# Reordering the copies, the set-up and the first steps of the masked attention in a fused transformer kernel on one core

### What does this kernel compute?

```python
x = x + rope_cross_attention(_layernorm(x), ctx, ...)          # stage a_
x = x + quantised_ffn(_layernorm(x), w_gate, w_up, w_down)     # stage b_
x = x + masked_cross_attention(_layernorm(x), ctx, mask, ...)  # stage c_
x = x + top1_experts(_layernorm(x), Wg, bg, We, be)            # stage d_

def _L0_ffn_ref(x, ...):
    xq = _act_fake_quant(x, clip_x[0])
    gate = einsum('bsh,ih->bsi', xq, fake_quant(w_gate))
    up = einsum('bsh,ih->bsi', xq, fake_quant(w_up))
    h = _act_fake_quant(silu(gate) * up, clip_down[0])
    return einsum('bsi,hi->bsh', h, fake_quant(w_down))

def _L1_xattn_ref(q, k, v, mask, ...):       # 16 heads of 32, 128 keys
    Q, K, V = split_heads(q @ Wq.T + bq), split_heads(k @ Wk.T + bk), split_heads(v @ Wv.T + bv)
    scores = einsum('bhqd,bhkd->bhqk', Q, K) / sqrt(32)
    scores = where(mask, 1e-09, scores)
    ctx = einsum('bhqk,bhkd->bhqd', softmax(scores), V)
    return merge_heads(ctx) @ Wo.T + bo
```

### What was edited?

Every engine's work stays the same in amount but for one operation that changes its engine; the rest is order:

- FFN: ScalarE's copy of a turned block comes after the Silu of its step.
- Masked attention, set-up: wo_lo is computed by VectorE instead of GpSimd; GpSimd adds the bias to four tiles instead of two before tile 0; ScalarE's Exp on a dummy value, which loads its table, comes after the queries, the router's weights and x_high; the statistics of tile 4 come ahead of tile 0.
- Tiles 0 and 1: VectorE finds all three maxima of tile 0 before anything else, and inverts, normalises and takes low parts in another order; ScalarE takes two groups of exponentials of tile 1 ahead of the second queries.
- gate_constants() moves from tile 1 to the end of tile 2.

```diff
--- before.py
+++ after.py
@@ -1305,14 +1305,14 @@
                     for n in range(CHUNKS):
                         for i in range(IT):
                             u = n * IT + i
-                            if i >= IT - KB and n + 1 < CHUNKS:
-                                take_turned(n + 1, i - (IT - KB))
                             act.wait_ge(gate_full, u + 1)
                             if u >= RING:
                                 act.wait_ge(up_used, u - RING + 1)
                             nc.scalar.activation(silu[:, u % RING, :], gate_ps[:, u % RING, :], ACT.Silu, scale=gate_scale[:, i:i + 1]).then_inc(silu_ready, 1)
                             if i < TPC and n + 1 < CHUNKS:
                                 scale_rows(n + 1, i)
+                            if i >= IT - KB and n + 1 < CHUNKS:
+                                take_turned(n + 1, i - (IT - KB))
                             if n == CHUNKS - 1 and 2 <= i < 2 + DOWN_GROUPS:
                                 take_down(i - 2)
 
@@ -1811,11 +1811,9 @@
 
                 for t in range(2 * NT):
                     deviation(t, t % 2)
-                pool.wait_ge(weight_hi, 2)
-                pool.wait_ge(weight_lo, 1)
-                nc.gpsimd.tensor_tensor(wo_lo[:], wo[:], wo_hi[:], ALU.subtract).then_inc(weight_lo, 1)
-                for t in range(NT):
+                for t in range(2 * NT):
                     add_bias(t)
+                deviation(2 * NT, 0)
 
                 def body(n, j, b, b_before, b_next):
                     for t, s in enumerate(plan(n)):
@@ -1825,11 +1823,9 @@
                             scale(tile, t, 0)
                             scale(tile, t, 1)
                         if first:
-                            deviation(2 * NT, 0)
+                            add_bias(2 * NT)
                             scale(tile, t, 2)
                             scale(tile, t, 3)
-                            for early in range(NT, 2 * NT + 1):
-                                add_bias(early)
                         if s["N"]:
                             deviation(tile + 2 * NT + 1, (t + 1) % 2)
                         if t < NT and not first:
@@ -1887,8 +1883,6 @@
                                          ACT.Identity, bias=bias[:, 1, g:g + 1]).then_inc(freed["act"], 1)
                 act.wait_ge(ld_wo, 16)
                 nc.scalar.copy(wo_hi[:], wo[:]).then_inc(weight_hi, 1)
-                act.wait_ge(half_ready, 1)
-                nc.scalar.activation(total[:, 1, 0:1], minus_half[:], ACT.Exp)
                 act.wait_ge(bias_ready, 1)
                 for m in range(KB):
                     queries(0, m, PRE_Q + m + 1, bank[(PRE_Q + m) % NB])
@@ -1896,6 +1890,9 @@
                 for t in range(NT):
                     x_high(NT + t, 1, t, PRE_T2 + t + 1, bank[(PRE_T2 + t) % NB])
 
+                act.wait_ge(half_ready, 1)
+                nc.scalar.activation(total[:, 1, 0:1], minus_half[:], ACT.Exp)
+
                 def body(n, j, b, b_before, b_next):
                     for t, s in enumerate(plan(n)):
                         tile = n * NT + t
@@ -1909,10 +1906,10 @@
                             for h in (0, 1):
                                 turned_probs(here(f"PT{h}").full, here(f"PT{h}").out, t, h)
                             queries(1 - j, 2 * t, here("Qa").full, here("Qa").out)
-                            exponentials(1, 1, 0)
+                            for h in (0, 1):
+                                exponentials(1, 1, h)
                             queries(1 - j, 2 * t + 1, here("Qb").full, here("Qb").out)
                             x_high(tile + 2 * NT, j, t, here("T").full, here("T").out)
-                            exponentials(1, 1, 1)
                             continue
                         second = isinstance(n, int) and tile == 1
                         if "PT2" in s:
@@ -1920,19 +1917,16 @@
                                 turned_probs(here(f"PT{h}").full, here(f"PT{h}").out, t - 1, h)
                         if t < NT and not second:
                             exponentials(tile, t, 0)
-                        if "Qa" in s and not second:
+                        if "Qa" in s:
                             queries(1 - j, 2 * t, here("Qa").full, here("Qa").out)
                         if "T" in s and not left(n):
                             x_high(tile + 2 * NT, j, t, here("T").full, here("T").out)
-                        if t < NT:
-                            exponentials(tile, t, 2 if second else 1)
-                        if second:
-                            queries(1 - j, 2 * t, here("Qa").full, here("Qa").out)
+                        if t < NT and not second:
+                            exponentials(tile, t, 1)
                         if "Qb" in s:
                             queries(1 - j, 2 * t + 1, here("Qb").full, here("Qb").out)
-                        if t < NT and not second:
+                        if t < NT:
                             exponentials(tile, t, 2)
-                        if t < NT:
                             exponentials(tile, t, 3)
                         if "T" in s and left(n):
                             x_high(tile + 2 * NT, j, t, here("T").full, here("T").out)
@@ -2051,6 +2045,9 @@
                 for tile in range(NT, 2 * NT):
                     norm_stats(tile, tile % 2)
                     norm_row(tile, tile % 2)
+                dve.wait_ge(weight_hi, 2)
+                nc.vector.tensor_tensor(wo_lo[:], wo[:], wo_hi[:], ALU.subtract).then_inc(weight_lo, 1)
+                norm_stats(2 * NT, 0)
                 head = ch.k
 
                 def add_values(b):
@@ -2061,40 +2058,34 @@
                 def first_step():
 
                     dve.wait_ge(ld_mask, 16)
-                    find_tops(0, 0, 0, 0)
-                    find_tops(0, 0, 0, 1)
-                    mask_scores(0, 0, 0, 2)
-                    invert(0, 0, 0)
-                    take_tops(2)
-                    invert(0, 0, 1)
+                    for i in range(TOPS):
+                        find_tops(0, 0, 0, i)
                     for tile in range(NT):
                         x_low(NT + tile, 1, tile, bank[(PRE_T2 + tile) % NB])
-                    norm_stats(2 * NT, 0)
+                    invert(0, 0, 0)
+                    invert(0, 0, 1)
+                    norm_row(2 * NT, 0)
+                    add_values(0)
+                    norm_stats(2 * NT + 1, 1)
+                    add_values(1)
                     invert(0, 0, 2)
-                    add_values(0)
                     invert(0, 0, 3)
-                    norm_row(2 * NT, 0)
-                    add_values(1)
                     for i in range(TOPS):
                         find_tops(1, 0, 1, i)
-                    x_low(2 * NT, 0, 0, use(0, 0, 0, "T").out)
-                    norm_stats(2 * NT + 1, 1)
+                    norm_row(2 * NT + 1, 1)
                     invert(1, 1, 0)
                     invert(1, 1, 1)
-                    norm_row(2 * NT + 1, 1)
+                    x_low(2 * NT, 0, 0, use(0, 0, 0, "T").out)
 
                 def body(n, j, b, b_before, b_next):
-                    in_front = not isinstance(n, int) or n >= 1
                     if left(n, 2):
-                        ch.base, ch.k = n * DVE_STEPS + head + (2 if in_front else 0), 0
+                        ch.base, ch.k = n * DVE_STEPS + head, 0
                     for t, s in enumerate(plan(n)):
                         tile = n * NT + t
                         if isinstance(n, int) and tile == 0:
                             first_step()
                             continue
                         second = isinstance(n, int) and tile == 1
-                        if second:
-                            gate_constants()
                         if isinstance(n, int) and n == LAST and t == NT:
                             dve.wait_ge(experts.out_full, 1)
                             gate_top(2)
@@ -2129,6 +2120,8 @@
                             x_low(tile + 2 * NT, j, t, use(n, j, t, "T").out)
                         if "W" in s:
                             attn_low(use(n, j, t, "W"), tile - 1)
+                        if isinstance(n, int) and n == 1 and t == 0:
+                            gate_constants()
                         if isinstance(n, int) and n == LAST and t < NT:
                             dve.wait_ge(bank_full, gate_use[t].full)
                             gate_top(t)
@@ -2138,7 +2131,7 @@
                         if isinstance(n, int) and n == LAST - 1 and t == NT - 1:
                             gate_aggregate(slice(TILES - 2 * TPC, TILES - TPC))
                             gate_deviations(0)
-                    assert not left(n, 3) or ch.k == DVE_STEPS + (0 if in_front else 2), ch.k
+                    assert not left(n, 3) or ch.k == DVE_STEPS, ch.k
 
                 def last_rows():
```

### What does the profiler show before the change?

One profiled execution on the slowest core, in us unless ns is written; L12 is line 12 of the kernel. 1 busy time (PEld: TensorE's weight loads), 2 busy tenths in 40 slices (PEclk: granted clock), 3 DMA queues, 4 the chain that ended last, 5 costly groups with the idle time before them and its releaser, 6 DMA issues. The chain is left out here.

```text
span 1490.8 us, 30422 instructions
## 1 busy us (share of the span) xinstructions
PE 1428.9 (96%) x10634; PEld 1072.7 (72%) x10634; DVE 1198.6 (80%) x2580; ACT 886.6 (59%) x2090; POOL 523.3 (35%) x507
## 2 busy tenths in 40 slices
PE   7999999999999999899998999999999989998996
PEld 5777777777777777644453467888888877776885
DVE  5778787887788765688878979999999986787775
ACT  2544444444444443666667848999999876773342
POOL 0122222222222222200003656655556654664333
PEclk9999999999999999999999999999999999999998
DMA  8511111110111102122305710000000025225541
GB/s 291 193 47 46 46 46 46 46 42 8 37 43 36 46 9 78 47 117 127 146 1 230 299 42 3 4 2 3 3 4 4 4 86 204 102 94 200 191 153 54
DMA packets 47810, 118.37 MB, mean 79 GB/s; under 512 B 9422, under 2 KB 15950, under 8 KB 46032
## 3 DMA queue, kind: packets, MB, share of 16 engines
q1 hardware_dynamic: 42016, 100.03, 18.8%
q0 software_dynamic: 5680, 16.85, 2.9%
HBM read 78.90 MB, written 39.80 MB: 80 GB/s over the span
## 5 line engine op out<-in xcount | busy, mean ns | idle before, releaser
L1866 ACT ACTIVATE c_probs<-c_score,c_minus_top 128x128 f32<-128x128 f32 x512 | 181.7, 382 | 27.8 <-DVE c_minus_top L2012 25.5
L1809 POOL TENSOR_TENSOR c_probs<-c_probs,c_recip 128x512 f32<-128x512 f32 x128 | 140.5, 1101 | 132.0 <-DVE c_recip L2022 128.1
L700 POOL TENSOR_TENSOR a_attn_lo_parts<-a_attn,a_attn_hi_parts 128x512 fp32r<-128x512 f32 x64 | 80.6, 1292 | 200.6 <-ACT a_attn_hi_parts L762 200.6
L758 ACT COPY a_attn<-a_pv_ps 128x512 f32<-128x512 f32 x64 | 36.7, 573 | 145.4 <-PE a_pv_ps L1068 145.4
L1483 POOL TENSOR_TENSOR xres<-xres,b_delta 128x512 f32<-128x512 f32 x24 | 48.3, 2028 | 205.2 <-DVE b_delta L1540 205.2
L1866 ACT ACTIVATION_READ_ACCUMULATOR c_probs<-c_score,c_minus_top 128x1 f32 x512 | 112.8, 220 | 0.0
L430 PE MATMUL a_bank<-a_x_hi_parts,a_wq_hi 128*128 128x256 f32 x512 | 106.5, 289 | 0.4 <-PEq L445 0.3
L696 POOL TENSOR_TENSOR a_x_lo_parts<-a_x_full,a_x_hi_parts 128x512 fp32r<-128x512 f32 x30 | 38.1, 1291 | 193.0 <-ACT a_x_hi_parts L733 193.0
L430 PE MATMUL a_bank<-a_x_lo_parts,a_wq_hi 128*128 128x256 f32 x512 | 102.5, 282 | 0.0
L430 PE MATMUL a_bank<-a_x_hi_parts,a_wq_lo 128*128 128x256 f32 x512 | 102.4, 281 | 0.0
L727 ACT ACTIVATE a_x_full<-a_bank,a_shift,a_gain 128x256 f32<-128x256 f32 x60 | 30.3, 556 | 119.4 <-PE a_bank L422 119.4
(11 more groups left out here) (358 smaller groups left out, 4283.8 us busy)
## 6 DMA issues: line engine op xcount, KB each, us to landing
hidden<-b_hidden SPq DMA_DIRECT2D x5, 2816.0 KB, 8.1
b_hidden<-hidden SPq DMA_DIRECT2D x5, 2816.0 KB, 10.3
xres<-in_x SPq DMA_DIRECT2D x8, 1024.0 KB, 14.2
d_we<-in_we SPq DMA_DIRECT2D x8, 1024.0 KB, 6.8
xres<-in_w_gate_up SPq DMA_DIRECT2D x7, 1024.0 KB, 5.4
d_got<-rows SPq DMA_DIRECT2D x20, 258.0 KB, 3.0
xres<-rows SPq DMA_DIRECT2D x19, 258.0 KB, 2.8
a_rot<-in_rot SPq DMA_DIRECT2D x16, 256.0 KB, 3.0
```

The lines of the kernel that those rows point to most:

```text
L700: nc.gpsimd.tensor_tensor(of_spread(attn_lo, g), of_spread(attn, g), of_spread(attn_hi, g), ALU.subtract).then_inc(attn_lo_ready, 1)
L1809: nc.gpsimd.tensor_tensor(part, part, recip[:, t % 2, heads].unsqueeze(2).to_broadcast([P, QUADS, KEYS]), ALU.mult).then_inc(scaled, 1)
L1866: last = nc.scalar.activation(probs[:, t, at, :], score_ps[:, h, g, :], ACT.Exp, bias=minus_top[:, h, g:g + 1], accum_out=total[:, t, at:a ...
```

### What were the times without the change?

| what | value |
| --- | --- |
| time, median of 3 | 1491.7 us (1490.89 to 1492.66) |
| the profiled execution | 1492.66 us, span in the trace 1490.8 us |
| busy over the span | PE 96%, DVE 80%, ACT 59%, PEld 72%, POOL 35% |
| 600 to 789 us (gate and up half of the FFN) | PE 181.99, DVE 152.62, ACT 121.22, POOL 10.85 us busy of 189.00 |
| 790 to 871 us (down half) | PE 77.66, DVE 73.09, ACT 59.09, POOL 48.02 us busy of 81.00 |
| 872 to 930 us (set-up and first tiles of the masked attention) | PE 51.71, DVE 49.93, ACT 43.81, POOL 32.17 us busy of 58.00 |
| 930 to 1000 us (steady tiles) | PE 69.71, DVE 64.66, ACT 64.60, POOL 42.54 us busy of 70.00 |
| granted TensorE clock, 872 to 1200 us | 1.00 |

### What was predicted before the run?

TensorE was taken as the limit in the FFN's gate and up half. The sum was 1491.7 + 4.6 (chunk boundaries) - 0.6 (masked attention's filling) = 1495.7 us, with a range of 1492.8 to 1497.8 us.

### What happened to the run time?

New time over old: 1.0057, so slower.

The changed kernel takes 1499.89 us (median; 1498.57 to 1502.16) against 1491.16 us for the kernel before (1490.55 to 1492.66). The ratio is 1.0057, with a 95% interval of 1.0045 to 1.0069: 8.7 us slower by the medians. The profiled execution has a span of 1498.9 us, against 1490.8 us before, so the two traces differ by 8.1 us.

A forecast was written before the change was run, and what follows sets the result against it.

The forecast's parts named there:

- The direction, slower: Whole kernel: the FFN loses more than the masked attention returns; chance 0.72 of being slower by over 0.2%.
- The fourth copy at the chunk boundary: FFN gate and up half: the next chunk's first matmul waits about 0.65 us at each of 7 boundaries, 4.6 us more.
- The filling of the masked attention: Set-up and first tiles of the masked attention: a net gain of 0.6 us, anything from -2.5 to +1.5 us.
- The scaling in tile 1: Masked attention, tile 1: earlier rows and earlier GpSimd scaling should shorten TensorE's 1.69 us wait.
- gate_constants(): the delay: Masked attention: gate_constants, mostly a 0.99 us cast, leaves tile 1 and delays VectorE in tile 2; not sized separately.
- The first maxima and the table load: Masked attention's filling: first maxima about 0.6 us earlier; the 1.28 us table load takes that back and a little more.
- Absorption: Nothing absorbs the FFN boundary loss, as TensorE alone sets the pace there; the masked attention's steady tiles stay unchanged.

### Why was the prediction wrong?

The direction, slower, was right; the size was 4.0 us by forecast (4.6 us lost in the FFN, 0.6 us gained in the masked attention) and 8.7 us by measurement. By the two traces, which differ by 8.1 us, it has three causes: ScalarE's late copies in the FFN cost 4.0 us, the filling of the masked attention cost 3.1 us instead of gaining 0.6 us, and stretches of half clock on TensorE at the start of two stages cost 2.9 us that the sum did not have. Together that is 10.0 us; 1.9 us came back elsewhere.

**The fourth copy at the chunk boundary: the mechanism held, the term was slightly too large.** I expected the next chunk's first matmul to wait for the copy behind the Silu, 0.65 us at each of 7 boundaries, 4.6 us. Measured: 0.56 us each, and 4.0 us over the gate half. The copy started 0.10 us before the trace has the Silu end, where I had set one strictly behind the other. Moving the first three copies and leaving the fourth gave 1491.43 us, a ratio of 1.0000 (0.9990 to 1.0009), so the fourth copy is all of it. This is the largest single cause of the slowdown. With the FFN part alone the kernel took 1497.89 us, a ratio of 1.0034 (1.0024 to 1.0044), of which 3.9 us are in the gate half and the rest goes with the clock below.

**The filling of the masked attention: this step failed, and in sign.** I expected a net gain of 0.6 us, and at worst a loss of 2.5 us, from earlier first maxima, earlier scaling by GpSimd in tile 1 and the move of gate_constants(). The scaling in tile 1 came as expected: TensorE's 1.69 us wait for it is gone, and the step from the scores of tile 1 to those of tile 2 went from 14.74 to 13.85 us. But I passed over what the new order does in tile 0: VectorE first finds all three maxima and takes two low parts, and only then inverts the first sums, 3.44 us after they were ready (0.98 us before the change). GpSimd waited 4.83 us for that, TensorE 2.01 us for GpSimd, and then TensorE's granted clock was 0.52 through the second tile's scores, which took 1.93 us instead of 1.17. The step from the scores of tile 0 to those of tile 1 grew from 10.48 to 13.12 us, and the whole stretch from tile 0 to tile 4 by 3.1 us. Putting these two inversions back returned 2.5 us of it, the half clock included. With gate_constants() back in tile 1 as well, and without the FFN part, the stretch is 0.54 us shorter than before (45.20 against 45.74 us) and the kernel takes 1490.83 us, a ratio of 0.9989 (0.9978 to 0.9999). That is close to the gain of my forecast, but only for the edits that remain when the two costly ones are out. With the whole of the masked attention's part and no FFN part it takes 1494.34 us, a ratio of 1.0015 (1.0006 to 1.0025), so a gain of 0.6 us is ruled out for the change as it stands.

**gate_constants(): the delay was foreseen but not sized.** I had it leave tile 1 and delay VectorE in tile 2, and took both into the net. From the scores of tile 2 to those of tile 4 the changed kernel takes 21.9 us instead of 20.5: 1.4 us. Of two variants that differ in its place and in the FFN part, the one with it in tile 2 takes 1.2 us longer from tile 3 to tile 4, and the same time from tile 1 to tile 2 (13.10 and 13.12 us). So moving it out of tile 1 gave nothing, and it cost 1.2 us where it went.

**The first maxima and the table load: wrong in detail.** I expected the first maxima 0.6 us earlier, as GpSimd no longer held VectorE, and the table load to take that back. They came later: masking starts 3.0 us after the scores' start instead of 2.0 us. I had counted the subtraction as gone, but it now takes VectorE's own time ahead of the maxima: 3.36 us, while the same shape for another weight took 2.29 us with GpSimd idle. GpSimd was adding the bias all the while, and needed 7.20 us for four additions, 1.8 us each, where one takes 1.28 us in the median of the kernel before. The table load ended before the first maximum was there and held up no exponential. With the two inversions back the first step is still 0.9 us longer than before, about what the maxima come later by; no run here takes that apart further. The Trainium skill says of this (SBUF — State Buffer, "Who interferes with whom") that VectorE and GpSimd share a pair of ports as an exclusive lock, and that a VectorE instruction with two SBUF inputs contends with a GpSimd instruction that reads SBUF. The trace agrees for the subtraction, whose two inputs lie in SBUF, in that both it and the additions got longer; which of them held the pair when, it doesn't show.

**TensorE's clock: missing from the sum.** In the trace of the changed kernel the granted clock is 0.50 between 795 and 798 us and again between 880 and 882 us, behind the starts of the down half and of the masked attention, where TensorE had idled 2.1 us and 1.8 us. Before, the first of these was shorter and the second absent. The down half and the set-up got 1.2 and 1.7 us longer, 2.9 us in all, and the work and these idle times are the same in both kernels. The kernel with the FFN part alone showed the same two losses (1.4 and 1.7 us), the one with the masked attention's part alone neither. A kernel whose gate half was made 4.3 us longer with extra matmuls and no gaps showed both again (1.1 and 1.7 us) and took 1497.47 us, a ratio of 1.0042 (1.0026 to 1.0059), 2 us more than its added matmuls by the middle of that interval, whose lower end leaves nothing over. So the gaps at the chunk boundaries aren't needed for it. That the later start of the stages brings it is the likely reading, not a shown one. It doesn't come in every execution: the changed kernel with the two inversions put back has the same FFN edit, and neither loss is in its trace; and the kernel before has executions at a clock of 0.987 to 0.989 too, 1492.0 to 1496.5 us long. The Trainium skill (TensorE: Matmul & The Clock Gate, "What's actually happening") says that the activity monitor behind the clock is free-running and isn't restarted by the kernel; these runs fit that, but no run here sets the phase by hand, so why one execution falls and another doesn't stays open.

**Absorption: nearly right.** I said that the steady tiles would neither absorb nor add. From the scores of tile 4 to those of tile 31 the changed kernel takes 282.8 us, 0.6 us less than before. The other two traces with the late gate_constants() have 282.8 us too, and those without it 283.1 to 283.4 us, so a little of the delay comes back there.

The sum by the two traces: 4.0 us for the fourth copies, 1.2 + 1.7 us for the low clock at two stage starts, 3.1 us for the filling of the masked attention, less 0.6 us in the steady tiles and less 1.3 us ahead of the changed code: 8.1 us. The last one is a difference between two executions ahead of everything that the change touches.

### What carries over to other kernels?

An operation that feeds the next chunk goes ahead of one that feeds only the current step when both wait on the same engine at the boundary, and here only the last of a series mattered: 0.56 us at each boundary, and nothing for the three before it. When the order of an in-order engine is changed, follow each small result (here a 0.17 us reciprocal) to whoever waits for it, in every tile of the filling; two of them, the first held back until 3.4 us after its sums were ready, cost 2.5 us with the half clock that followed. An operation that is taken off one engine costs its time on the other: here 3.36 us ahead of the first maxima. And where a stage starts behind an idle time of about 2 us on TensorE, allow for a microsecond or two either way, as the same code ran there at full clock in one execution and at half clock in another.

### What did the runs show of the hardware?

- A short idle time can be followed by half clock, or not. In tile 0 of the changed kernel TensorE waited 2.01 us and ran at 0.52 afterwards; with the masked attention's part alone it waited 2.02 us and ran at 0.50 until past 905 us, which cost 1.4 us more; in the kernel before, a wait of 1.69 us in tile 1 left the clock at 1.00. At the start of the masked attention TensorE idled 1.8 us in both kernels; before, the clock stayed at 1.00, and in the changed kernel it fell to 0.50.
- The granted clock over a run sorts the times of one kernel: in 25 executions that were taken together the kernel before took 1489.68 to 1492.25 us at 0.991 and 1492.03 to 1494.99 us at 0.988 to 0.990.
- VectorE and GpSimd slow each other on SBUF operands: 1.50 us instead of 0.55 us for a normalisation, 3.36 instead of 2.29 us for a subtraction of 2048 columns, and 1.8 instead of 1.28 us for GpSimd's addition of 512. In the kernel before, a normalisation that began 0.07 us behind GpSimd's 4.58 us subtraction took 4.79 us and ended 0.28 us behind it: it waited for nearly the whole of it.
